# A second layer norm whose sums come from ScalarE's copies

**Profiler page.** One profiled execution on the slowest core, in us unless ns is written; L12 is line 12 of the kernel. 1 busy time (PEld: TensorE's weight loads), 2 busy tenths in 40 slices (PEclk: granted clock), 3 DMA queues, 4 the chain that ended last, 5 costly groups with the idle time before them and its releaser, 6 DMA issues.

```text
span 476.9 us, 12203 instructions
## 1 busy us (share of the span) xinstructions
PE 449.0 (94%) x3219; PEld 390.0 (82%) x3219; DVE 453.1 (95%) x3252; ACT 369.7 (78%) x840; POOL 353.0 (74%) x563
## 2 busy tenths in 40 slices
PE   8897879999999999999999999999999999989994
PEld 4545658888889898989888898989889887889993
DVE  4898999999999999999999999999999999996696
ACT  3687778888888888888888788887879777655662
POOL 5996775969696969788796969696987867687320
PEclk9977978999999999999999999999999999999998
DMA  8930000000000000000000000000000000000135
GB/s 279 285 120 0 2 1 1 3 1 2 3 1 2 2 2 1 3 1 1 2 1 3 1 2 2 1 2 2 0 3 2 1 1 3 2 3 0 45 112 198
DMA packets 12884, 13.06 MB, mean 27 GB/s; under 512 B 1168, under 2 KB 12688, under 8 KB 12816
## 3 DMA queue, kind: packets, MB, share of 16 engines
q1 hardware_dynamic: 12384, 12.25, 8.0%
q10 hardware_dynamic: 432, 0.05, 0.1%
HBM read 8.10 MB, written 4.19 MB: 26 GB/s over the span
## 4 chain that ended last, share of the span: by engine, by line
PE 75%; ACT 9%; DVE 7%; POOL 4%; issue 2%; DMA 1%; SPq 0%; ACTq 0%; DVEq 0%; POOLq 0%
PE g_ps L1373 25%; PE c_ps L1460 13%; PE pt_ps L1335 8%; PE o_ps L1481 7%; PE s_ps L1499 5%; PE c_ps L1324 5%; PE c_ps L1373 4%; ACT kept L1049 3%; PE s_ps L1373 3%; ACT ctxnT L1128 2%; DVE top L702 2%; PE o_ps L1471 2%; DVE kept L708 1%; DVE neg L708 1%; DMA xres<-x_dram 1%
## 5 line engine op out<-in xcount | busy, mean ns | idle before, releaser
L702 DVE MAX8 top<-neg 128x8 f32<-128x77 f32 (+1 forms) x1024 | 151.2, 231 | 0.0
L708 DVE MATCH_REPLACE8 neg<-top,neg 128x77 f32<-128x77 f32 x512 | 107.9, 231 | 0.0
L708 DVE MATCH_REPLACE8 kept<-top,neg 128x77 f32<-128x77 f32 x512 | 107.0, 228 | 0.2 <-issue 0.2
L1460 PE MATMUL c_ps<-vbd,probT 128*128 128x51 f32 (+2 forms) x640 | 76.4, 276 | 1.2 <-ACT probT L968 1.2
L1460 PEld LDWEIGHTS c_ps<-vbd,probT 128*128 128x128 f32 (+1 forms) x640 | 74.9, 193 | 1.9 <-ACT probT L968 1.5
L476 POOL TENSOR_TENSOR neg<-neg,negmin 128x1232 f32<-128x1232 f32 x31 | 70.4, 2272 | 4.9 <-DVE negmin L747 4.7
L471 POOL TENSOR_TENSOR xres<-xres,attn 128x256 f32<-128x256 f32 x31 | 22.8, 735 | 50.0 <-ACT attn L1041 49.6
L1499 PE MATMUL s_ps<-kbd,qT 64*128 64x154 f32 (+2 forms) x320 | 56.0, 403 | 0.0
L968 ACT ACTIVATE probT<-pt_ps,escale 128x512 f32<-128x512 f32 x64 | 44.3, 696 | 12.2 <-PE pt_ps L1335 12.2
L1335 PE MATMUL pt_ps<-ident,kept 128*128 128x128 f32 x320 | 47.3, 278 | 6.3 <-ACT kept L1049 3.7
L1499 PEld LDWEIGHTS s_ps<-kbd,qT 64*128 64x128 f32 (+1 forms) x320 | 34.2, 194 | 19.9 <-issue 15.1
(11 more groups left out here) (262 smaller groups left out, 1220.3 us busy)
## 6 DMA issues: line engine op xcount, KB each, us to landing
xres<-x_dram SPq DMA_DIRECT2D x16, 256.0 KB, 4.2
out_dram<-xres SPq DMA_DIRECT2D x16, 256.0 KB, 2.2
hpre<-w_ffn_dram SPq DMA_DIRECT2D x1, 2048.0 KB, 12.4
hpre<-w_attn_dram SPq DMA_DIRECT2D x2, 256.0 KB, 5.2
brow<-brows_dram SPq DMA_DIRECT2D x1, 384.0 KB, 6.2
hpre<-ctxT_dram SPq DMA_DIRECT2D x1, 308.0 KB, 3.6
wa<-w_attn_dram SPq DMA_DIRECT2D x1, 256.0 KB, 5.5
wa<-w_attn_dram SPq DMA_DIRECT2D x8, 32.0 KB, 5.3
```

What stands on the lines that cost most here:

```text
L702: done = nc.vector.max(top[:, h], neg[:, u, h, 0:NF if top is top1 else NK])
L708: done = nc.vector.match_replace(dst[:, u, h, 0:NK], top[:, h], neg[:, u, h, 0:NK], -BIG)
L1460: last = mm(c_ps[:, h0 * (DH + 1):(h0 + nh) * (DH + 1)], probT[0:rows(c), v, c], vbd[0:rows(c), bass.ds(b, 1), c, 0:nh * (DH + 1)] .rearra ...
```

**Starting point.**

| what | value |
| --- | --- |
| median of 3 runs | 479.27 us (477.58 to 479.33) |
| the profiled execution | 478.59 us, span 476.9 us |
| mean granted TensorE clock | 0.972 of full speed |
| PE busy | 449.0 us, 94% of the span |
| DVE busy | 453.1 us, 95% |
| ACT busy | 369.7 us, 78% |
| POOL busy | 353.0 us, 74% |
| chain that ended last | PE 75%, ACT 9%, DVE 7%, POOL 4%, issue 2%, DMA 1% |

**Task.**

```python
def layernorm(x):
    m, v = x.mean(-1), x.var(-1)
    return (x - m) / sqrt(v + 1e-5)

# attention: 16 heads of 16, only the 64 largest of 77 scores of a row are kept
scores = q @ k.T / sqrt(16)
scores = keep_top_k(scores, 64)
attn = softmax(scores) @ v @ wo.T + wo_b
x = x + tanh(g_xattn) * attn

# feed-forward part on the second norm, a recurrence over the 4 batches
y = layernorm(x)
f, i = sigmoid(y @ wf.T + c @ uf.T + bf), sigmoid(y @ wi.T + c @ ui.T + bi)
g = tanh(y @ wc.T + c @ uc.T + bc)
c = f * c + i * g
h = tanh(y @ wo.T + c_final @ uo.T + bo)
x = x + tanh(g_ffn) * h
```

**Patch.** For tiles 0 to 29 VectorE's bn_stats goes. ScalarE's copy of attn also accumulates the row's sum (sum2). GpSimd joins it with the mean of the tile before the residual, which the first norm has already made (mv1), and the mean of the bias row (bases, second_mean). ScalarE then squares the deviations from that mean and accumulates them (second_square, placed after the first of three exponentials), and GpSimd makes the inverse deviation out of it (second_deviation) in place of joined_deviation. VectorE no longer waits for x2_in and rstd2 in its slots; in the last slot its reciprocal comes behind the first 12 heads' match_replace. ScalarE waits for mean2_in before it writes attn anew.

```diff
@@ -373,25 +375,36 @@
                 hold(pool, held, rs_in, t + 1)
                 nc.gpsimd.tensor_scalar(nm[:], mv[:, 0:1], rs[:], -1.0, ALU.mult, ALU.mult).then_inc(rstd, 1)
 
-            def joined_deviation(t):
-
-                pool.wait_ge(ln2_stat, t + 1)
-                nc.gpsimd.tensor_tensor(apart2[:, 0:1], st2[:, 1:2], st2[:, 4:5], ALU.subtract).then_inc(ln2_apart, 1)
-                nc.gpsimd.tensor_tensor(both2[:], st2[:, 1:3], st2[:, 4:6], ALU.add).then_inc(ln2_joined, 1)
-                pool.wait_ge(ln2_apart, 2 * t + 1)
-                nc.gpsimd.tensor_scalar(apart2[:, 1:2], apart2[:, 0:1], apart2[:, 0:1], 0.25, ALU.mult, ALU.mult
-                                        ).then_inc(ln2_apart, 1)
-                pool.wait_ge(ln2_joined, t + 1)
-                pool.wait_ge(ln2_apart, 2 * t + 2)
-                nc.gpsimd.tensor_scalar(ve2[:], both2[:, 1:2], 1.0 / D, apart2[:, 1:2], ALU.mult, ALU.add
-                                        ).then_inc(ln2_var_in, 1)
-                pool.wait_ge(ln2_var_in, t + 1)
-                nc.gpsimd.tensor_scalar(ve2[:], ve2[:], EPS, None, ALU.add).then_inc(ln2_eps, 1)
-                pool.wait_ge(ln2_eps, t + 1)
-                at_least(pool, yhat_in, t)
+            def bases(lo):
+
+                if lo == 0:
+                    pool.wait_ge(bias_summed, 1)
+                    nc.gpsimd.tensor_scalar(negbias[:], bias_sum[:], -1.0 / D, None, ALU.mult).then_inc(base2_in, 1)
+                    pool.wait_ge(base2_in, 1)
+                if lo < ON_ACT:
+                    pool.wait_ge(ln1_var, lo + 2)
+                else:
+                    pool.wait_ge(ln1_sum, lo - ON_ACT + 2)
+                nc.gpsimd.tensor_scalar(base2[:], mv1[:, lo:lo + 2, 0], -1.0 if lo < ON_ACT else -1.0 / D, negbias[:],
+                                        ALU.mult, ALU.add).then_inc(base2_in, 1)
+
+            def second_mean(s):
+
+                pool.wait_ge(attn_in, s + 1)
+                pool.wait_ge(base2_in, s // 2 + 2)
+                nc.gpsimd.tensor_scalar(negmean2[:], sum2[:], -1.0 / D, base2[:, s % 2:s % 2 + 1], ALU.mult, ALU.add
+                                        ).then_inc(mean2_in, 1)
+
+            def second_deviation(s):
+
+                pool.wait_ge(square2_in, s + 1)
+                nc.gpsimd.tensor_scalar(ve2[:], square2[:], 1.0 / D, EPS, ALU.mult, ALU.add).then_inc(ln2_eps, 1)
+                pool.wait_ge(ln2_eps, s + 1)
+                at_least(pool, yhat_in, s)
                 nc.gpsimd.tensor_tensor(rs2[:], ve2[:], minus_half[:], ALU.pow).then_inc(rs2_in, 1)
-                pool.wait_ge(rs2_in, t + 1)
-                nc.gpsimd.tensor_scalar(nm2[:], both2[:, 0:1], rs2[:], -0.5, ALU.mult, ALU.mult).then_inc(rstd2, 1)
+                pool.wait_ge(rs2_in, s + 1)
+                pool.wait_ge(mean2_in, s + 1)
+                nc.gpsimd.tensor_scalar(nm2[:], negmean2[:], rs2[:], None, ALU.mult).then_inc(rstd2, 1)
 
             def weights_low(ns):
 
@@ -488,6 +501,7 @@
             def slot(i, u):
                 t = 2 * i + u
                 if there(t - 2):
+                    second_mean(t - 2)
                     residual(t - 2)
                 if u == 0:
                     if there(i - 3, IT):
@@ -508,7 +522,7 @@
                     if t + 5 in range(ON_ACT, T):
                         summed_deviations(t + 5)
                 if there(t - 2):
-                    joined_deviation(t - 2)
+                    second_deviation(t - 2)
                 if u == 0 and t + 8 in range(ON_ACT, T):
                     first_means(t + 8)
                 if t == 1:
@@ -528,6 +542,8 @@
                     state_low(i - 1)
                 if u == 1 and there(i - 2, IT):
                     input_gate(i - 2)
+                if u == 1 and 1 <= t < T - 2:
+                    bases(t - 1)
 
             def input_gate(k):
                 hold(pool, held, gate_done, 4 * k + 2)
@@ -610,8 +626,9 @@
             slot(IT - 1, 0)
 
 
+            second_mean(T - 3)
             residual(T - 3)
-            joined_deviation(T - 3)
+            second_deviation(T - 3)
             bias_rows()
             pool.wait_ge(yT_in, IT - 1)
             nc.gpsimd.tensor_tensor(last_yTl[:], yT[:], last_yTh[:].bitcast(F32), ALU.subtract).then_inc(yTl_in, 1)
@@ -708,6 +725,13 @@
                     done = nc.vector.match_replace(dst[:, u, h, 0:NK], top[:, h], neg[:, u, h, 0:NK], -BIG)
                 return done
 
+            def reciprocals(t):
+
+                at_least(dve, ctxs_in, t)
+                at_least(dve, ctxn_in, t - 1)
+                nc.vector.reciprocal(rden[:], ctxs[:].rearrange("p (h d) -> p h d", d=DH + 1)[:, :, DH]
+                                     ).then_inc(rden_in, 1)
+
             def slot(i, u):
                 t = 2 * i + u
                 if t == 0:
@@ -728,11 +752,6 @@
                     take_out(neg, top1, u, range(BEFORE_STATS))
                 if AHEAD <= t + AHEAD < ON_ACT:
                     variance(t + AHEAD)
-                if there(t - 2):
-                    s = t - 2
-                    hold(dve, held, x2_in, s + 1)
-                    hold(dve, held, rstd2, s)
-                    nc.vector.bn_stats(st2[:], xres[:, bass.ds(s, 1), :]).then_inc(ln2_stat, 1)
                 if there(t):
                     take_out(neg, top1, u, range(BEFORE_STATS, BEFORE_STATS + 3))
                 if there(t):
@@ -750,16 +769,15 @@
                     hold(dve, held, left_in, t + 1)
                     largest(top2, u, range(FIRST_HEADS)).then_inc(top2_in, 1)
                     largest(top2, u, range(FIRST_HEADS, H)).then_inc(top2_in, 1)
-                if there(t - 1):
-                    at_least(dve, ctxs_in, t)
-                    at_least(dve, ctxn_in, t - 1)
-                    nc.vector.reciprocal(rden[:], ctxs[:].rearrange("p (h d) -> p h d", d=DH + 1)[:, :, DH]
-                                         ).then_inc(rden_in, 1)
+                if there(t - 1) and t != T - 1:
+                    reciprocals(t)
                 if there(t):
                     at_least(dve, probT_ps, 3 * (t - 1))
                     dve.wait_ge(top2_in, 2 * t + 1)
                     take_out(kept, top2, u, range(FIRST_HEADS))
                     dve.wait_ge(top2_in, 2 * t + 2)
+                    if t == T - 1:
+                        reciprocals(t)
                     take_out(kept, top2, u, range(FIRST_HEADS, H)).then_inc(kept_in, 1)
 
             def state_low(j):
@@ -907,6 +925,14 @@
                 nc.scalar.activation(xhat[:, v], xres[:, s], ACT.Square, bias=nm1[:, s:s + 1], scale=1.0,
                                      accum_out=mv1[:, s, 1:2]).then_inc(ln1_square, 1)
 
+            def second_square(s, u):
+
+                at_least(act, yT_ps, s // 2)
+                act.wait_ge(x2_in, s + 1)
+                act.wait_ge(mean2_in, s + 1)
+                nc.scalar.activation(yhat[:, u], xres[:, s], ACT.Square, bias=negmean2[:], scale=1.0,
+                                     accum_out=square2[:]).then_inc(square2_in, 1)
+
             def normalise(s):
 
                 at_least(act, xT_ps, s - 1)
@@ -1037,8 +1063,10 @@
                 if there(t - 2):
                     s = t - 2
                     at_least(act, x2_in, s)
+                    at_least(act, mean2_in, s)
                     at_least(act, attn_ps, s + 1)
-                    nc.scalar.activation(attn[:], o_ps[:, D:2 * D], ACT.Copy, scale=tg[:, 0:1]).then_inc(attn_in, 1)
+                    nc.scalar.activation(attn[:], o_ps[:, D:2 * D], ACT.Copy, scale=tg[:, 0:1],
+                                         accum_out=sum2[:]).then_inc(attn_in, 1)
                 if there(t - 1):
                     s, v = t - 1, 1 - u
 
@@ -1084,6 +1112,8 @@
                     act.wait_ge(pool_set, 14 + KC)
                 if there(t - 1):
                     exps(i, u, (0,))
+                if there(t - 2):
+                    second_square(t - 2, u)
                 if u == 0 and there(k - 1, IT):
                     at_least(act, wfl_in, 8)
                     gate(k - 1, 3)
@@ -1097,9 +1127,10 @@
                     gate(k, 1)
                 if u == 1 and there(t + 4):
                     normalise(t + 4)
+                context(t - 1)
                 if t == 1:
+                    nc.scalar.activation(attn[:], tgbo, ACT.Copy, accum_out=bias_sum[:]).then_inc(bias_summed, 1)
                     weights_high(range(4, 8))
-                context(t - 1)
                 if there(t - 2):
                     s = t - 2
                     at_least(act, yT_ps, i - 1)
@@ -1185,8 +1216,10 @@
             def attention(s):
 
                 at_least(act, x2_in, s)
+                at_least(act, mean2_in, s, T - 2)
                 at_least(act, attn_ps, s + 1)
-                nc.scalar.activation(attn[:], o_ps[:, D:2 * D], ACT.Copy, scale=tg[:, 0:1]).then_inc(attn_in, 1)
```

(13 more changed lines are left out.)

**Outcome.** Change in run time: +3.1%.

| | before | after |
| --- | --- | --- |
| median | 479.0 us of 4 runs (477.58 to 479.33) | 493.99 us of 4 runs (491.86 to 494.73) |
| ratio, 95% interval | | 1.031 [1.0287, 1.0333] |
| the profiled execution, span | 478.59 us, 476.9 us | 491.86 us, 490.0 us |
| mean granted TensorE clock | 0.972 | 0.963 (0.957 to 0.963 over the four runs) |
| PE, DVE, ACT, POOL busy | 449.0, 453.1, 369.7, 353.0 us | 455.5, 445.0, 387.4, 339.2 us |

The kernel became 3.1% slower, 15 us. The profiled run is the fastest of the four of the kernel after; the others took 1.5 to 2.9 us more, at a mean clock of 0.957 or 0.958. From the page of the kernel after: the span, the busy times and the chain that ended last, by engine.

The account below looks back on a forecast made before the run. It took a loop of TensorE and ScalarE as the pace, VectorE level. Path costs +3.9 us, VectorE's savings -1.8, tail -0.5: about +1.6 on 479.3, less hidden slack, so 480.3 us, between 474.0 and 485.0.

Parts of the forecast that it names:

- TensorE with ScalarE's copies sets the pace, VectorE is level but not ahead: In the steady slots of 13 us, a loop of TensorE and ScalarE was read as the pace, VectorE level with it.
- The rival, VectorE as the true pace: In 30 slots, VectorE sets the pace and each loses 0.3 us: about 471 us; faster by over 0.5% had 0.30.
- About 1.8 us gained before 100 us: Before 100 us, VectorE's savings count in four to five slots, at most 0.43 us each: about -1.8 us.
- 0.5 us in the tail: In the tail, GpSimd's shorter chain for the last norms was to give -0.5 us.
- GpSimd's saving: On GpSimd, five small operations of 0.2 to 0.26 us go, of which three to four come back.
- The accumulator's read between attn and kept costs 0.19 us in every second slot: On ScalarE between attn and kept, the first accumulator read costs about 0.19 us in every second slot.
- The square makes the context products wait 0.1 us, by the later exponentials: In even slots, the square ahead of the second and third exponentials makes TensorE's context products wait an estimated 0.1 us.
- The clock would stay up: On TensorE, the prediction's sum held no term for a change of the granted clock; nothing was stated.

**Why the prediction was wrong, and what it had right.**

The main cause of the loss is one place in ScalarE's order: the square of the second norm stands ahead of the copy of c_ps to hpre that frees the bank for TensorE's context products (the softmax weights times the values). In every second slot, a slot being the pipeline's step for one tile, it delays their start by 0.48 us; and behind the idle gap of 0.34 us that this leaves on TensorE, the granted clock fell to half in 4 of 12 such slots, at 1.6 us each. With the square moved behind that copy, and all else of the change kept, the kernel took 481.0 us (ratio 1.0064 [1.0041, 1.0087]) in place of 494.0 (ratio 1.031); with an unused square of 360 columns put ahead of the copy in the kernel before, which has nothing else of the change, that kernel took 492.0 us (ratio 1.0277 [1.0246, 1.0309]).

- *TensorE with ScalarE's copies sets the pace, VectorE is level but not ahead.* Right. With VectorE's bn_stats left out of the kernel before, the time stayed (477.75 us, ratio 0.9996 [0.998, 1.0012]), the slots kept their 13.16 and 12.87 us, and VectorE was idle 1.1 us in 50, where it had been full. A VectorE busy 49.98 of 50 us looked like a bound; that the chain of waits never passed through it was the better evidence. The rival, VectorE as the true pace and a kernel of 471 us, fell with it.
- *About 1.8 us gained before 100 us, where VectorE is full and TensorE is not, and 0.5 us in the tail.* Not to be told from nothing. The fifth group of TensorE's transposes of ctxn, of which each slot has one, comes 1.0 us earlier in the profile after (95.45 against 96.42 us), but over the profiles of this study it comes between 94.3 and 97.4 us with no order in it, and without the statistics the kernel before gained 0.04%, with an interval of about 0.16% either way. Nor were the 0.5 us in the tail there: from the 29th transposes of ctxn to the end both profiles need 68 us (67.8 before, 68.1 after). GpSimd's saving was larger than read: of the five small operations that went, three to four were to come back, but only two and a half a tile did (563 instructions before, 489 after). No time came of it.
- *The accumulator's read between attn and kept costs 0.19 us in every second slot.* Right in place, too large in size. The read moves the start of the magnitudes (kept) by 0.10 us, from 0.37 to 0.47 us behind the start of the copy, as they start before the read ends. The odd slots grew by 0.14 us, from 12.87 to 13.01, 1.7 us over 12 of them; with the sum taken off the copies of attn in the kernel after they fell back to 12.91. Where the other 0.04 us come from was not tried.
- *The square makes the context products wait 0.1 us, by the later exponentials.* This is the step that failed: the wait was 0.48 us, and it was not for the exponentials. I looked only at what the products read, probT, and not at what they write. The bank c_ps is freed by a copy that stands between the first and the second exponential. The square delays that copy by 0.49 us; in both kernels the products start 0.10 us behind its end, so the delay went to TensorE whole, and the even slots grew from 13.16 to 13.66 us. Without the square they take 13.18 us. The wait that I had in mind exists, but only where the copy is out of the way: with the square behind the copy the products start on time and take 0.15 us more (2.54 in place of 2.39 us), and the even slots 13.33 us. That my 0.1 us comes near this is luck, as in the kernel after nothing waited for it.
- *The clock would stay up.* I did not say so, but the sum had no term for it. The gap of 0.34 us, with the context products behind it, stands in 12 slots between 100 and 410 us, and in four of them it was followed by a granted clock of half, 1.2 in place of 2.4 GHz; each of the four slots took 1.6 us more, 6.4 us together. Before, the clock stood at 1.00 in every 50 us window from 100 to 400 us. With the gap cut to 0.25 us (a square of 152 columns) no such stretch came and the kernel took 484.1 us; with it at 0.34 us they came in the kernel before too, given nothing but the longer unused square (492.0 us, five falls). The Trainium skill, in "TensorE: Matmul & The Clock Gate", section "A second HAM failure mode: psum-queue depth-cycling", tells of a kernel in which short idle moments of TensorE between groups of matmuls came often enough to make the clock swing between its two levels. The traces of this case agree at gaps of 0.34 us, and show no such swing at 0.25 us.

The sum of the terms as measured: 12 x (0.48 + 0.02 + 0.14) = 7.7 us of longer slots and 6.4 us of half clock, 14.1 us, less 0.3 us for the one slot that was long before as well: the 13.8 us by which the profile after falls behind in those 24 slots (the two spans differ by 13.1 us, as the start is 1.0 us shorter and the tail 0.3 us longer). (The 0.02 us are what remains in an even slot with no square, 13.18 against 13.16.) The medians differ by 15 us, as the profiled run is the fastest of the four; one more fall of 1.6 us would fit the others, with their mean clock of 0.957 or 0.958 in place of 0.963, but no trace of them shows it.

What stays open: why the clock falls behind just these gaps and not behind others of the same size, such as the 0.32 us ahead of o_ps's products in each kernel, or the 0.36 us ahead of kept's transposes, which stand also in the kernels with the square moved or left out, whose clock stayed up. That was not tried. Nor is it shown why the clock fell in four of the 12 slots and not in the others.

**What to carry to other kernels.**

When work is added ahead of others in the order of an engine that is not the bottleneck, list for each of the instructions behind it both who reads its output and whose output bank it frees, and take from the timeline the slack of each. Here there was none: the next writer of the bank started 0.10 us behind the copy that freed it, with and without the change. The chain of waits did not show it, as the wait left no idle time on TensorE in the kernel before. A change of the order of two lines was worth 12 us. Work taken off an engine that is busy all the time is worth something only if the chain of waits passes through it; leaving it out in the kernel before costs one run and tells.

**What the runs showed of the hardware.**

The granted clock fell to half behind an idle gap of TensorE's of 0.34 us with the context products after it, in 4, 5 and 5 of 12 such slots in the profiles of three kernels, and each fall cost 1.6 us more. Gaps of 0.25 and 0.26 us at the same place, in the profiles of three other kernels, never brought it in 12 slots each. The loss is thus not in proportion to the gap: 0.25 us gave kernels of 484.1, 484.1 and 484.5 us, 0.34 us kernels of 492.0, 494.0 and 494.6 us.

TensorE's first matmul into a bank started 0.10 us after the end of the ScalarE copy that emptied it, in every even slot between 100 and 405 us of each profile. On ScalarE a square with its sum (0.51 and 0.20 us by their own lengths) put the next instruction off by 0.49 us, and a sum read of 0.19 us behind a copy by 0.10 us.
